# Attention in four steps of four heads instead of eight units of two

### Which function is being tuned?

```python
# MHA (L0_attn); x is (8, 256, 512), Wq (16, 512, 32)
q = jnp.einsum('btc,hcd->bhtd', x, Wq) + bq[None, :, None, :]
scores = jnp.einsum('bhtd,bhsd->bhts', q, k) * scale
probs = jax.nn.softmax(scores + causal, axis=-1)
y = jnp.einsum('bhts,bhsd->bhtd', probs, v)
x = _layernorm(x + (y.transpose(0, 2, 1, 3).reshape(Bn, Tn, H * D) @ Wo + bo))
# GQA (L1_attn)
xq, xk = _apply_rope(q, cos, sin), _apply_rope(k, cos, sin)   # rounded to bf16
qk = jnp.where(causal, jnp.einsum('bhtd,bhsd->bhts', xq, xk), -jnp.inf)
attn = jax.nn.softmax(qk, axis=-1) * N_EMBED ** (-0.5)
# cross (L1_xattn)
Q, K, V = query @ Wq.T + bq, key_value @ Wk.T + bk, key_value @ Wv.T + bv
```

### What does the change do?

A round has four steps of four heads. On TensorE each step does the outputs of the group two steps back, the scores of four heads, then twice the turns of a pair of the group before, each with its jobs behind it; before, scores came first and jobs stood between units. MHA and cross issue the scores of four heads together, GQA pair by pair. The second head of each pair is copied out of the ring by ScalarE, the first by VectorE. The transposes of x (now N) are done one batch further ahead, at the end of a round. The rotation is done in four parts, each with its own semaphores, instead of two. The row maximum, the exponentials, the reciprocals and the scaling still go by pairs. The core of the diff (the lines of counting semaphores are left out):

```diff
-        PB = 4
-        p_sb = sb("p_sb", [P, PB, 2, NT, T], F32)
+        p_sb = sb("p_sb", [P, 2, HG, NT, T], F32)
...
+            JOBS = [([("Q", 0)], [("Q", 1)]),
+                    ([("Y", 0)], [("Y", 1)]),
+                    ([("KV", 0)], [("KV", 1), ("N", 0)]),
+                    ([], [("TQ", 0), ("TK", 0), ("N", 1)])]
...
+            JOBS = [([("QK", 0)], [("V", 0)]),
+                    ([("Y", 0)], [("Y", 1)]),
+                    ([("QK", 1)], [("QK", 2)]),
+                    ([("V", 1)], [("QK", 3), ("N", 0), ("N", 1)])]
...
+        ring = [x for g in range(NG) for x in [("out", (g - 1) % NG, 0)] + [("turned", g, h) for h in range(HG)]]
...
+        def of_act(what, n, a):
+            return what == "turned" and a % 2 == 1
...
+                for g in range(NG):
+                    if g:
+                        normalise(g - 1, 1, b)
                     elif r.has_prev:
-                        normalise(U - 1, b - 1)
-                    if u == 0 and cross and r.has_next:
-                        context_lo()
-                    if u == 1:
+                        normalise(NG - 1, 1, b - 1)
+                    if g == 0:
                         take_values()
-                    if u == 3:
+                    if g == 1:
                         take_last_values()
-                    if gqa and r.has_next and u == 3:
-                        times_sin(0)
-                    if gqa and r.has_next and u == 4:
-                        times_sin(1)
-                    if u == 6 and r.has_prev:
-                        root()
-                    if u == 7:
+                        if gqa and r.has_next:
+                            times_sin(1)
+                    if g == 2 and gqa and r.has_next:
+                        times_sin(2)
+                    if g == 3:
+                        if r.has_prev:
+                            root()
                         residual()
+                    normalise(g, 0, b)
+                    if gqa and r.has_next:
+                        if g == 0:
+                            times_sin(0)
+                        if g == 2:
+                            times_sin(3)
+                if cross and r.has_x:
+                    context_lo(b + 2)
...
+                    for pairs in ([[0], [1]] if gqa else [[0, 1]]):
+                        wait(pe, exp_ready, (b * NG + g) * 2 - 1 + pairs[-1])
+                        heads = [h for p in pairs for h in range(HG)[PAIRS[p]]]
+                        for tt in range(NT):
+                            for h in heads:
+                                rows = slice(h * DH, (h + 1) * DH)
+                                last = nc.tensor.matmul(s_ps[:, h, place[tt]:place[tt] + keys[tt]],
+                                                        qT[rows, g, tt * P:(tt + 1) * P], kT[rows, g, 0:keys[tt]],
+                                                        start=tt == 0, stop=tt == NT - 1 and not causal)
+                        if causal:
+                            for h in heads:
+
+                                o = s_ps[:, h, :].rearrange("p (c s) -> p c s", s=P)[:, 0:3:2, :]
+                                last = nc.tensor.matmul(o, c.ident16[:, :], c.mask4[:, 0:2, P:2 * P], start=False, stop=True)
+                        last.then_inc(s_full, len(pairs))
...
+                for g in range(NG):
+                    if r.has_prev or not out_at(g)[1]:
+                        values(out_at(g)[0], b - out_at(g)[1])
+                    scores(g)
+                    for n, slot in enumerate(JOBS[g]):
+                        if r.has_prev or not turned_at(g)[1]:
+                            turn(turned_at(g)[0], n, b - turned_at(g)[1])
+                        for job in slot:
+                            do(job)
...
+                def copy_turned(g, p, b):
+                    h = range(HG)[PAIRS[p]][1]
+                    at, bank = ring_at("turned", g, h, b)
+                    act.wait_ge(ring_full, at + 1)
+                    nc.scalar.activation(pT_sb[:, g % 2, h, 0:PT_COLS], ring_ps[:, bank, 0:PT_COLS],
+                                         ACT.Copy).then_inc(act_emptied, 1)
...
+                for g in range(NG):
+                    for p in range(2):
+                        exponentials(g, p)
+                        if r.has_prev or not turned_at(g)[1]:
+                            copy_turned(turned_at(g)[0], p, b - turned_at(g)[1])
+                    if cross and r.has_x and g == NG - 1:
+                        split_context(b + 2)
+                    for job in JOBS[g][1]:
+                        if job[0] == "N" and r.has_x:
+                            split_x(job)
...
+                def copy_turned(g, p, b):
+                    h = range(HG)[PAIRS[p]][0]
+                    at, bank = ring_at("turned", g, h, b)
+                    dve.wait_ge(ring_full, at + 1)
+                    nc.vector.tensor_copy(pT_sb[:, g % 2, h, 0:PT_COLS], ring_ps[:, bank, 0:PT_COLS]).then_inc(dve_emptied, 1)
...
+                for g in range(NG):
+                    if r.has_prev or not out_at(g)[1]:
+                        split_out(out_at(g)[0], b - out_at(g)[1])
+                    row_max(g)
+                    if g == 3:
+                        layernorm(2)
+                    rope = gqa and r.has_next
+                    for n, slot in enumerate(JOBS[g]):
+                        if r.has_prev or not turned_at(g)[1]:
+                            copy_turned(turned_at(g)[0], n, b - turned_at(g)[1])
+                        invert(g, n)
+                        if rope and (g, n) == (3, 0):
+                            rotate(2)
+                            rotate(3)
+                        for job in slot:
+                            empty(job)
+                            if rope and job[0] == "KV":
+                                times_cos(NT + job[1])
+                        if rope and (g, n) == (0, 1):
                             times_cos(0)
-                        elif u == 3:
                             times_cos(1)
-                        elif u == 5:
+                        if rope and (g, n) == (1, 1):
                             rotate(0)
-                        elif u == 6:
                             rotate(1)
-                    if u == Y_STEP:
+                    if g == 2:
                         layernorm(0)
-                    elif u == 6:
                         layernorm(1)
-                        layernorm(2)
-                    elif u == 7:
+                    if g == 3:
                         layernorm(3)
```

More of the change, by code:

```diff
@@ L251, in attention, with __init__ @@
+        STEADY = [j for step in JOBS for slot in step for j in slot]
+        LAST_V = ("KV", 1) if gqa else ("V", 1)
         class Round:
-            def __init__(self, b, units=True, has_next=True, has_prev=True):
+            def __init__(self, b, units=True, has_next=True, has_prev=True, has_x=True):
                 self.b, self.units, self.has_next, self.has_prev = b, units, has_next, has_prev
[L255 to L261, removed]
+                self.has_x = has_next and has_x
+                has = {"Y": has_prev, "N": self.has_x}
+                self.jobs = [j for j in (STEADY if units or not has_next else FIRST) if has.get(j[0], has_next)]
+                early = len(FIRST) + len(STEADY) - 2
@@ L302, in rounds, with wait_emptied, turned_at, out_at @@
                 run(Round(b))
-            run(Round(B - 2))
+            run(Round(B - 2, has_x=False))
             run(Round(B - 1, has_next=False))
             run(Round(B, units=False, has_next=False))
[L310 to L314, removed]
+        ring = [x for g in range(NG) for x in [("out", (g - 1) % NG, 0)] + [("turned", g, h) for h in range(HG)]]
         RING = len(ring)
         assert RING % 2 == 0
-        BEFORE = 3
+        SKIPPED = 1
         def ring_at(what, n, a, b):
-            i = ring.index((what, n, a)) + BEFORE - (RING if what == "turned" and n == 0 else 0)
+            i = ring.index((what, n, a)) + (RING if (what, n) == ("out", NG - 1) else 0) - SKIPPED
             return b * RING + i, i % 2
+        def of_act(what, n, a):
+            return what == "turned" and a % 2 == 1
+        ACT_RING = sum(of_act(*x) for x in ring)
+        def wait_emptied(eng, what, n, a, b, back=0, only_last=False):
+            i = ring_at(what, n, a, 0)[0] - back
+            if i <= 0 and isinstance(b, int) and b == 0:
+                return
+            order = [ring[(j + SKIPPED) % RING] for j in range(i)]
+            by_act = sum(of_act(*x) for x in order)
+            last = of_act(*ring[(i - 1 + SKIPPED) % RING])
+            if last or not only_last:
+                wait(eng, act_emptied, b * ACT_RING + by_act)
+            if not last or not only_last:
+                wait(eng, dve_emptied, b * (RING - ACT_RING) + i - by_act)
```

(153 more changed lines are left out.)

166 lines of the change are left out of this document (60 added, 106 removed).

### Where does the old version spend its time?

One profiled execution on the slowest core, in us unless ns is written; L12 is line 12 of the kernel. 1 busy time (PEld: TensorE's weight loads), 2 busy tenths in 40 slices (PEclk: granted clock), 3 DMA queues, 4 the chain that ended last, 5 costly groups with the idle time before them and its releaser, 6 DMA issues. The chain is left out here.

```text
span 2661.5 us, 45753 instructions
## 1 busy us (share of the span) xinstructions
PE 2141.1 (80%) x14866; PEld 1715.8 (64%) x14867; DVE 1737.9 (65%) x3652; ACT 694.5 (26%) x2151; POOL 1199.1 (45%) x1596
## 2 busy tenths in 40 slices
PE   7999986777699999699987058887588998957776
PEld 6777755777688998688986036665377777633332
DVE  4666665997777667444343557878456666638987
ACT  3333331220311111121211023333233333323332
POOL 2434345996355555434241625555234344413333
PEclk9999987996899999899998568888699999889998
DMA  4213125652634333434322721010211110031111
GB/s 143 72 64 112 69 111 143 131 128 76 209 103 123 102 101 122 139 123 130 119 99 91 203 96 33 32 39 32 95 59 46 32 49 31 25 131 36 47 47 40
DMA packets 117086, 238.37 MB, mean 90 GB/s; under 512 B 12704, under 2 KB 33824, under 8 KB 114944
## 3 DMA queue, kind: packets, MB, share of 16 engines
q1 hardware_dynamic: 97920, 180.56, 20.6%
q0 software_dynamic: 9856, 39.85, 4.7%
q10 hardware_dynamic: 9216, 16.78, 3.1%
HBM read 160.97 MB, written 76.19 MB: 89 GB/s over the span
## 5 line engine op out<-in xcount | busy, mean ns | idle before, releaser
L92 PE MATMUL moes_gu_ps<-moes_xT_hi,moes_wu_hi 128*128 128x256 f32 x704 | 202.3, 287 | 7.8 <-DVE moes_wd_lo L1691 7.8
L412 POOL TENSOR_SCALAR mha_p_sb<-mha_p_sb,mha_rsum 128x128 f32<-128x128 f32 (+1 forms) x256 | 104.0, 425 | 220.9 <-DVE mha_rsum L774 220.8
L93 PE MATMUL moes_gu_ps<-moes_xT_lo,moes_wu_hi 128*128 128x256 f32 x704 | 202.0, 287 | 0.0
L94 PE MATMUL moes_gu_ps<-moes_xT_hi,moes_wu_lo 128*128 128x256 f32 x704 | 201.8, 287 | 0.0
L412 POOL TENSOR_SCALAR cross_p_sb<-cross_p_sb,cross_rsum 128x256 f32<-128x256 f32 x256 | 117.7, 478 | 177.6 <-DVE cross_rsum L774 177.6
L412 POOL TENSOR_SCALAR gqa_p_sb<-gqa_p_sb,gqa_rsum 128x128 f32<-128x128 f32 (+1 forms) x256 | 112.3, 439 | 141.1 <-DVE gqa_rsum L774 126.0
L668 ACT ACTIVATE cross_p_sb<-cross_s_ps,cross_nmax 128x256 f32<-128x256 f32 x256 | 117.8, 472 | 218.6 <-DVE cross_nmax L768 218.5
L92 PE MATMUL moee_gu_ps<-moee_xT_hi,moee_w_hi 128*128 128x256 f32 x504 | 147.8, 293 | 27.7 <-issue 27.7
L668 ACT ACTIVATE mha_p_sb<-mha_s_ps,mha_nmax 128x128 f32<-128x128 f32 (+1 forms) x256 | 104.2, 419 | 205.3 <-DVE mha_nmax L765 205.3
L668 ACT ACTIVATE gqa_p_sb<-gqa_s_ps,gqa_nmax 128x128 f32<-128x128 f32 (+1 forms) x256 | 104.1, 419 | 181.3 <-DVE gqa_nmax L765 181.3
L93 PE MATMUL moee_gu_ps<-moee_xT_lo,moee_w_hi 128*128 128x256 f32 x504 | 146.9, 292 | 0.0
(11 more groups left out here) (471 smaller groups left out, 7083.1 us busy)
## 6 DMA issues: line engine op xcount, KB each, us to landing
moee_wraw<-in_moe_experts POOLq DMA_DIRECT2D x24, 768.0 KB, 5.2
sorted_x<-mha_zeros SPq DMA_DIRECT2D x16, 1024.0 KB, 7.9
moes_mx_w<-in_mx_weights SPq DMA_DIRECT2D x48, 256.0 KB, 2.7
moee_x_sb<-sorted_x SPq DMA_DIRECT2D x22, 512.0 KB, 3.9
sorted_y<-moee_o_sb SPq DMA_DIRECT2D x21, 512.0 KB, 3.0
moes_stage<-in_moe_shared SPq DMA_DIRECT2D x11, 768.0 KB, 4.2
convb_strip_hi<-strips ACTq DMA_DIRECT2D x32, 256.0 KB, 3.7
convb_strip_lo<-strips ACTq DMA_DIRECT2D x32, 256.0 KB, 4.2
```

What stands on the lines that cost most here:

```text
L92: nc.tensor.matmul(out, lhs[0], rhs[0], start=first, stop=False)
L93: nc.tensor.matmul(out, lhs[0], rhs[1], start=False, stop=False)
L94: return nc.tensor.matmul(out, lhs[1], rhs[0], start=False, stop=last)
L412: last = nc.gpsimd.tensor_scalar(p, p, rsum[:, u % 2, a, tt:tt + 1], out_scale, ALU.mult, ALU.mult)
```

### How fast was the old version?

| | |
|---|---|
| median of three runs | 2666.41 us |
| the profiled execution | 2663.2 us, span 2661.5 us |
| mean granted clock of TensorE | 0.902 |
| busy share over the span: TensorE, VectorE, GpSimd, ScalarE | 80%, 65%, 45%, 26% |

### What happened to the run time?

Change in run time: -3.6%.

The changed kernel takes 2571.85 us (median of 4 runs, 2562.77 to 2575.59); the kernel before took 2667.77 us in the runs beside it. The ratio is 0.9637, with a 95% interval of 0.9607 to 0.9666. The profiled execution has a span of 2561.0 us where it was 2661.5.

A forecast was written before the change was run, and what follows sets the result against it. TensorE was taken to set the pace in MHA and cross, with VectorE close behind it in GQA. Gains of 33 + 22 + 12 + 13 + 2 = 82 us gave 2584 us, range 2545 to 2645.

The forecast's parts named there:

- Scores in cross: Cross attention on TensorE: scores of four heads cost about what two cost, saving 1 us per step over 32 steps, 33 us.
- The forecast's way to the other side: Four row groups overlap no further and VectorE's batch-end lump costs 2 us more in 24 batches: about 2715 us; slower 0.12.
- Scores in MHA: MHA on TensorE: four-head scores, with three quarters of cross's columns and the same mask work, save an estimated 22 us.
- Stalls for the output's split: TensorE's waits of 24.0, 22.7 and 27.8 us in MHA, GQA, cross: half counted back, 12, 10 and 13 us gained.
- the new transposes of x: Two transposes waiting for the last projection's emptying; one reason only half of the split stalls was counted as gained.
- GQA: GQA stage: no saving from scores, since pairs stay; 10 us of stalls gained, 8 us given back, leaving 2 us.
- The lump of work at the end of a batch: GQA's last step piles rotation, two emptyings and the layer norm onto VectorE while TensorE has little; 8 us given back.
- Half of the copies leaving VectorE: GQA: half of the ring's copies leave VectorE, set against the work piled on it in the last step; no separate size.

### Why the forecast held, and where its steps missed

The main cause is that scores of four heads run side by side on TensorE where two did: 16 instructions take 1.08 us in cross, as 8 took 1.06, so the busy time of scores and masks fell by 33.4 us in MHA and that of scores by 35.3 us in cross. Runs that undid it in one stage at a time show that it is the packing. With MHA's scores issued pair after pair, each pair with its masks behind it, MHA alone got 24.4 us longer; with matmuls over all rows that add zeros put between the pairs of cross, cross got 32.1 us longer than with the same matmuls behind all four heads. The Trainium skill, TensorEngine Tiling (Array Packing), Key Properties, says that tiles run independently and that a change of the tiling mode drains TensorE. The 16 instructions in 1.08 us agree with the first. With the added matmuls, two blocks of 1.07 us stood where one of 1.08 had, which fits the second; that it is a drain, and not only that these matmuls need every row group, was not shown. Undone so, the packing cost the whole kernel 21.0 and 28.3 us, about half of the 95.9 gained. The other half is put down to shorter waits, the clock and GQA; that was read from the traces and not undone one by one.

Step by step:

- **Scores in cross, forecast 33 us.** Busy time fell 35.3 us. The forecast read this off the outputs, four heads of which took 1.07 us where scores of two took 1.06. Outputs lie in tiles of 128 rows and 32 columns, scores in tiles of 32 rows and 128 columns, so this was a step from one kind of tile to the other; the 1.08 us measured bears it out. The forecast's way to the other side, that four row groups do not overlap further, is out.
- **Scores in MHA, forecast 22 us.** They gave 33.4: this term was too small. The forecast scaled the saving by the columns and kept the masks as they were. But the scores of two heads took 0.94 us in MHA (60.2 over 64 blocks) against 1.18 in cross, more than three quarters; with half as many blocks they fell from 60.2 to 32.2 us, and the masks behind them from 25.4 to 20.0.
- **Stalls for the output's split, forecast 12, 10 and 13 us gained in MHA, GQA and cross.** These terms were too large. TensorE's time without work fell by 2.0 us in MHA and 9.9 in cross and grew by 2.4 in GQA. The waits for the split did fall, by 14.0, 7.6 and 18.5 us, and the new transposes of x, which the forecast had charged for, wait 3.2 us in MHA and in cross. What it left out are the waits for the copies out of the ring, which grew by 10.7 us in MHA, 14.0 in GQA and 10.3 in cross; in MHA and cross they stand in the first and last rounds alone.
- **The clock, not in the forecast.** Before, cross waited for the split up to 3.3 us at a time; in one stretch the granted clock then fell to 0.50 and projection matmuls took 0.41 us instead of 0.28, though another wait of 3.25 us left the clock at 1.00. After, the longest wait is 2.3 us. The query and key projections took 11.9 us less in cross and 10.5 less in MHA, and nearly all of that is the clock: 101 and 78 of their 672 matmuls met it at 0.50 before, 6 and none after, while at full speed they take 0.28 us in both kernels. As they overlap, the stage time won back is less, about 9 and 7 us by an estimate from their starts, 0.12 us apart at full speed and 0.21 at half. That the shorter waits are what kept the clock up was not shown by a run.
- **GQA, forecast 2 us gained.** It gained 6.9: its busy time fell 9.3 us at a clock of 0.85 instead of 0.83. Its scores still go pair by pair with masks between, so no packing was added there. The lump of work at the end of a batch, charged with 8 us, shows as a wait for the rotated keys that grew from 1.7 to 11.6 us, about 1.2 us a batch. Which part of the change gave the 6.9 stays open.
- **Half of the copies leaving VectorE.** The forecast counted it as relief in GQA. With VectorE doing all copies again the kernel took 2563.57 us against 2571.85, and GQA 326.9 us against 329.9. No gain of it can be seen.

The order matters too. With the scores ahead of the outputs again, and the row maxima ahead of the split, the kernel took 2727.42 us, slower than before the change: the second turn then waits for two row maxima and a split, 53.8 to 64.4 us per stage. The two parts don't add: in the new order the scores hide the split, and packing makes them shorter. With MHA's scores unpacked the idle time ahead of the turns was 5.5 us, packed it is 18.8. That the forecast sum of 82 us came near the 95.9 measured is in part luck: the stalls were counted too high, MHA's scores too low, and the clock not at all.

### What carries over to other kernels?

Look for blocks of matmuls over few rows, in different row groups, with matmuls over all rows between them, and bring the blocks together: what counts is what stands between, not the order of the heads inside. When a block gets shorter, check what it had been hiding, and place the producer whose result must be processed by another engine ahead of it. A wait that names a busy engine is not yet a reason to move work off it: TensorE waited 21.2 us for VectorE's copies in GQA, and with twice as many copies on VectorE it waited 22.8, and the kernel was no slower.

### What did the runs show of the hardware?

- With all four instructions of one head ahead of those of the next in the program, the scores of a cross step still took 1.10 us (2024.25 to 2025.35), with four instructions under way from the first 0.1 us. With the scores issued pair after pair, the second pair began 0.03 us after the first, ahead of the first pair's last matmul. The Trainium skill, TensorE: Matmul & The Clock Gate, Part 3 (Packing small matmuls), has a reorder window for weight loads, and matmuls that start and end strictly in program order; in these records the matmuls of other row groups overtake too. The measurement decides here, with the reserve that the ends of matmuls in the profile are modelled.
- A wait and a semaphore between two blocks of scores cost nothing that can be seen (344.4 us for the cross stage against 344.7); two short matmuls over all rows between them cost a whole second block (79.5 us of scores in the stage against 39.5).
- Waits of the same length need not cost the clock alike: in cross before the change, the granted clock fell from 1.00 to 0.50 after one of 3.25 us that ended at 2100.55, and stayed at 1.00 after one of 3.25 us that ended at 2151.14.
